# A graph layer on one core: the second one-hot tile ahead of the scalar products, and the weights' release at the sum

## The chip, the cores and the metric

The kernel runs on one core of a Trainium2 chip. The metric is the time of one execution on the device in microseconds (us); lower is better. A change of about half a per cent is the least that a measurement of this kernel tells from none.

## What is computed

A graph layer with a residual. Nodes: N = 12500 of 160 features (64 scalars, 32 vectors of 3). Edges: E = 200000, sorted by target. Cut to what matters here:

```
h  = relu(layernorm(x))
x1s, x1v = linear maps of h, scaled by node attributes        # the gathered table, 12500 x 160
weight = silu(edge_length_embedded @ W_fc1) @ W_fc2           # per edge, 192 numbers: w0 w1 w2 w3
gs, gv = x1s[edge_src], x1v[edge_src]                         # gather by source
mid0a = w0 * gs * e_s
mid0b = w3 * (sum over c of gv * e_v) / sqrt(3)
mid1a = w1 * gs * e_v                                         # 3 components
mid1b = w2 * gv * e_s                                         # 3 components
agg = segment_sum([mid0a, mid0b, mid1a, mid1b], edge_dst) / 4 # 384 numbers per node
out = x + linear maps of agg and of h
```

The draw of the targets (12500 times the square of a uniform number, sorted) puts many edges on the first nodes and ever fewer on later ones, so windows of 128 nodes change rarely at the start of the edge list and often at its end.

## The kernel before

A first part (118 us) normalizes the nodes, writes the table x1 to memory and works out in which window of 128 nodes each tile of edges falls. Then comes the edge loop, with which this text deals. Edges go in tiles of 128 (one edge per partition), 1568 tiles with the padding; two tiles are a pair, two pairs a quad, two quads a body. There are 784 pairs and 196 bodies. The engines run their own loops and meet by semaphores:

- POOL (GpSimd) issues the gathers, one indirect DMA per tile (L411), two per pair, into a ring of 4 pairs (G). Ahead of each pair it takes one credit of `g_free`. The indices are read from SBUF (`idx`).
- PE (TensorE): the first map of the edge lengths (L864, bank_a), the second map (L882, bank_b, four instructions per pair, three pairs ahead), and the sum of nodes: per tile a one-hot matrix (`hot`) times the products (`prod`), 128x384, into bank_c (L967, two instructions per tile). Ahead of a pair's two tile sums it takes `prod_ready`; the first one's end gives `prod_free`.
- ACT (ScalarE): silu (L459) and the scaled weights (L484): eight instructions per pair, from bank_b times the edge's four attributes into the ring `wts` of 4 pairs. Ahead of each pair it takes `w_ready` from PE and `wts_free` from DVE.
- DVE (VectorE): for each pair it waits for both gathers and for `wts_ready`, and makes the 128x384 products and the one-hot tiles of the pair ahead.
- SP loads indices, lengths and attributes.

At a window change the sums of the closed window are copied out (ACT), turned and mapped (PE, L940 and L930), carried over (L921), and DVE makes one more one-hot tile (L710) and adds up the output (L719, L721, L725, L726).

DVE has two forms of the pair. The last 112 bodies run `pair` (L776 to L786, L739), which the change leaves alone. The first `EARLY` = 84 bodies (336 pairs) run `spread_pair`, which issues, in this order: `dot` (L754, gathered vectors times weights, 128x192), the first one-hot tile of the pair ahead (L743), the vector products (L757), the sum over components (L762, a reduction of `dot`), two scalar products (L765, 128x256 each, one per tile), and the second one-hot tile (L743 again), whose end gives `prod_ready`. L743 is the helper `make_hot_tile` and stands for both tiles. `wts_free` is given by the second L765.

```
act.sem_inc(wts_free, BP)           # on ACT, ahead of the loop; BP = 4
```

Of the kernel before, what the change touches and what calls it, by code (L numbers as in the profile page):

```python
# [8 lines left out]
ALU = mybir.AluOpType  # L9
ACT = mybir.ActivationFunctionType  # L10
AX = mybir.AxisListType
# [19 lines left out]
BT = BQ * QT  # L31
BP = BT // 2
# [23 lines left out]
def gnn_kernel(nc, x, dst_u, dst_t, src_q, attr_q, len_T, nv, wn_in, w, out):  # L56
# [7 lines left out]
    with ctx:  # L64
# [3 lines left out]
        def sem(name):  # L68
            return ctx.enter_context(nc.semaphore(name))
# [137 lines left out]
        wts_free = sem("wts_free")  # L207
        dot_done = sem("dot_done")
        prod_ready = sem("prod_ready")
# [14 lines left out]
        def take(eng, s, n=1):  # L224

            eng.wait_ge(s, n).then_inc(s, -n)  # L226
# [3 lines left out]
        def passes(eng):  # L230

            eng.wait_ge(row_loaded, 16)
            return eng.value_load(row[0:1, 2 * QUADS:2 * QUADS + 1], min_val=1, max_val=NB)

        def quads(eng, table, quad, between, early=None, turn=None):

            reps = passes(eng)
            words = [eng.alloc_register(f"quad_word{s}") for s in range(BQ)]  # L240
            win = eng.alloc_register("window")
            eng.reg_mov(win, 0)

            def enter():
                eng.reg_add(win, win, 1)
                return eng.snap(win, min_val=1, max_val=NB - 1)

            def window():
                return eng.snap(win, min_val=0, max_val=NB - 1)

            def body(g, one):
                for s in range(BQ):

                    def fetch():
                        eng.reg_load(words[(s + 1) % BQ],
                                     row[0:1, bass.ds(g * BQ + (table * QUADS + s + 1), 1)])

                    one(s, g, eng.snap(words[s]), enter, window, fetch)

            with eng.Fori(0, reps) as rep:  # L260
                eng.reg_load(words[0], row[0:1, table * QUADS:table * QUADS + 1])
                with eng.If(rep > 0):
                    between(enter)
                    eng.nop()
                loops = [(0, BODIES, quad)] if early is None else [(0, EARLY, early), (EARLY, BODIES, quad)]
                for first, end, one in loops:
                    if first:
                        turn()
                    eng.addr_align(BLOCK, max_nops=4)
                    with eng.Fori(first, end) as g:  # L270
                        body(g, one)
# [145 lines left out]
        def _(act):  # L417
# [52 lines left out]
            nc.scalar.activation(fold[96:128, 0:192], bank_o[96:128, 0:192], ACT.Copy)  # L470
            nc.scalar.activation(fold[:, 192:448], bank_o[:, 192:448], ACT.Copy).then_inc(fold_done, 1)

            act.sem_inc(wts_free, BP)
            act.sem_inc(out_stored, 16)
            act.sem_inc(xw_loaded, 16)

# [62 lines left out]
            late = act.alloc_register("late_windows")  # L539
# [15 lines left out]
                if s == 0:  # L555
                    act.reg_mov(late, 0)

            quads(act, 1, quad, lambda enter: act.reg_mov(late, 1))
            act.drain().then_inc(attr_free, 1)
            act.drain().then_inc(b_free, 1)  # L560
            for k in range(NB, NB + 5):
# [13 lines left out]
        def _(dve):  # L575
# [155 lines left out]
            def entered(k, col, window):  # L731
                carried(col, window)
                with dve.If(k > 3):
                    output((k - 4).with_bounds(min_val=0, max_val=NB - 1),
                           dve.snap(k & 1).with_bounds(min_val=0, max_val=1))
                    dve.nop()

            def make_hot(n, cols):
                return nc.vector.tensor_tensor(hot[:, n], iota_f[:].unsqueeze(1).to_broadcast([P, 2, P]),  # L739
                                               rel[:, cols].unsqueeze(2).to_broadcast([P, 2, P]), ALU.is_equal)  # L740

            def make_hot_tile(n, j, col):
                return nc.vector.tensor_scalar(hot[:, n, j, :], iota_f[:], rel[:, col], None, ALU.is_equal)  # L743

            def spread_pair(s, h, g, round_):


                n = s * 2 + h
                ahead = (n + 1) % BP
                for j in range(2):  # L750
                    dve.wait_ge(gathered[n * 2 + j], round_)
                take(dve, wts_ready)
                gv = G[:, n, :, S:D].rearrange("p j (c u) -> p j c u", c=3)
                nc.vector.tensor_tensor(dot[:, h], gv, wts[:, n, :, 1:4, S:MID], ALU.mult).then_inc(dot_done, 1)  # L754
                take(dve, prod_free)
                make_hot_tile(ahead, 0, bass.ds(g * BT + (n * 2 + 2), 1)).then_inc(g_free, 1)
                op = nc.vector.tensor_tensor(prod[:, n, :, 1:4, S:MID], gv,  # L757
                                             wts[:, n, :, 0:1, S:MID].to_broadcast([P, 2, 3, V]), ALU.mult)
                if h:
                    op.then_inc(idx_free, 1)  # L760
                take(dve, dot_done)
                nc.vector.tensor_reduce(prod[:, n, :, 0, S:MID], dot[:, h].rearrange("p j c u -> p j u c"),  # L762
                                        AX.X, ALU.add)
                for j in range(2):
                    op = nc.vector.tensor_tensor(prod[:, n, j, :, 0:S], wts[:, n, j, :, 0:S],  # L765
                                                 G[:, n, j, 0:S].unsqueeze(1).to_broadcast([P, 4, S]), ALU.mult)
                op.then_inc(wts_free, 1)
                make_hot_tile(ahead, 1, bass.ds(g * BT + (n * 2 + 3), 1)).then_inc(prod_ready, 1)

            def pair(s, h, g, round_):  # L770
                n = s * 2 + h
# [35 lines left out]
            def between(enter):  # L807
                nc.vector.tensor_scalar(rel[:], rel[:], -float(P), None, ALU.add)
                dve.drain()
                make_hot(0, slice(0, 2))  # L810
                entered(enter(), slice(TILES - 1, TILES), slice(NB, NB + 1))
# [6 lines left out]
            def spread_quad(*a):  # L818
                quad_of(spread_pair, *a)

            def last_rows_free():
                dve.drain().then_inc(g_free, 1)

            quads(dve, 0, quad, between, spread_quad, last_rows_free)
            for k in range(NB, NB + 4):
                output(k - 4, k % 2)
# [268 lines left out]
```

## Time and profile before

| | |
|---|---|
| time of the runs | 2202.78, 2203.66, 2212.04 us (median 2203.66) |
| the profiled execution, its own time | 2209.9 us |
| its span | 2208.1 us |
| granted TensorE clock, mean | 0.995 of full speed |
| window changes (L710) in the first loop and behind it | 18 and 79 |
| first gather | 118 us |
| POOL's 672 gathers for the 336 pairs of the first loop | 118 to about 1002 us |
| the second loop, 448 pairs | to about 2190 us |
| busy share PE / PEld / DVE / ACT / POOL | 96 / 66 / 80 / 84 / 72% |

PE is the matmul itself, PEld the load of weights, DVE VectorE, ACT ScalarE, POOL GpSimd. "Idle before" is the time without busy work ahead of an instruction, with what ended it: "issue" means that the engine waited for nothing that the profile shows, and an engine's name with q means its own sequencer. The busy time of POOL does not hold the time between two gathers.

### The profile page before, as it was taken

The numbers are of one execution on the slowest core, as the hardware profiler recorded it, in microseconds if no ns is written. First come the engines' busy times: TensorE is split into PE (matmuls) and PEld (weight loads), VectorE is DVE, ScalarE is ACT, GpSimd is POOL, SyncE is SP. The second block draws the span as 40 slices with busy tenths as digits, with TensorE's granted clock in tenths as the row PEclk, the third lists the DMA queues.
The fourth block names the chain that finished last, engine by engine and source line by source line (L and its number), as shares of the span: only waits on it lengthen the run. The fifth ranks groups of instructions, "written<-read, shape, count | busy, mean of one in ns | idle before, by whom it ended". The sixth has DMA issues, their size and how long they took to land. (4 is left out here: it accounts for less than half of the span.)

```text
span 2208.1 us, 64956 instructions
## 1 busy us (share of the span) xinstructions
PE 2121.9 (96%) x9843; PEld 1466.8 (66%) x9844; DVE 1762.2 (80%) x5847; ACT 1845.1 (84%) x7080; POOL 1594.2 (72%) x1595
## 2 busy tenths in 40 slices
PE   7989999999999999999999999999999999999998
PEld 7966556666666666666666666666666666676776
DVE  8947777887787787878878888788788788888887
ACT  5878888888888888888888888888888888888886
POOL 1057777777777777777777777777777777777775
PEclk9989999999999999999999999999999999999999
DMA  6522222222222232323332333333333333333333
GB/s 186 158 66 69 71 68 70 72 72 69 72 73 72 71 75 72 74 74 78 75 77 74 77 77 77 79 77 80 76 81 79 78 79 80 83 79 80 80 83 68
DMA packets 252615, 176.77 MB, mean 80 GB/s; under 512 B 147565, under 2 KB 223062, under 8 KB 252590
## 3 DMA queue, kind: packets, MB, share of 16 engines
q0 software_dynamic: 75792, 129.45, 22.1%
q1 hardware_dynamic: 147936, 30.87, 7.0%
q10 hardware_dynamic: 28862, 16.16, 2.5%
q8 instruction: 11, 0.18, 0.0%
q14 instruction: 14, 0.11, 0.0%
HBM read 160.24 MB, written 16.05 MB: 80 GB/s over the span
## 5 line engine op out<-in xcount | busy, mean ns | idle before, releaser
L411 POOL DMA_INDIRECT G<-x_table,idx x1568 | 1584.3, 1010 | 528.5 <-issue 346.5
L484 ACT ACTIVATE work<-bank_b,attr 128x96 f32<-128x96 f32 x6272 | 1509.4, 396 | 315.1 <-ACTq L226 292.5
L967 PE MATMUL bank_c<-work 128*128 128x384 f32 x3136 | 1184.3, 498 | 33.7 <-PEq L226 30.5
L967 PEld LDWEIGHTS bank_c<-work 128*128 128x128 f32 x3136 | 550.0, 190 | 338.8 <-issue 151.1
L882 PEld LDWEIGHTS bank_b<-wfc,hid 128*128 128x128 f32 x3148 | 543.0, 190 | 241.8 <-issue 102.6
L882 PE MATMUL bank_b<-wfc,hid 128*128 128x192 f32 x3148 | 649.1, 329 | 17.5 <-PEq L226 14.9
L782 DVE TENSOR_TENSOR work<-work,G 128x256 f32<-128x256 f32 x896 | 338.3, 418 | 0.0
L776 DVE TENSOR_TENSOR dot<-G,work 128x192 f32<-128x192 f32 x448 | 159.5, 356 | 174.5 <-DVEq L226 154.5
L459 ACT ACTIVATE hid<-bank_a 128x512 f32<-128x512 f32 x394 | 278.2, 706 | 0.0
L754 DVE TENSOR_TENSOR dot<-G,work 128x192 f32<-128x192 f32 x336 | 120.1, 357 | 181.6 <-DVEq L226 166.8
L765 DVE TENSOR_TENSOR work<-work,G 128x256 f32<-128x256 f32 x672 | 252.9, 416 | 0.0
L864 PE MATMUL bank_a<-lens,wfc 64*128 64x256 f32 (+1 forms) x1574 | 226.5, 404 | 4.7 <-PEq L226 3.2
L743 DVE TENSOR_SCALAR work<-iota_f,rel 128x128 f32<-128x128 f32 x672 | 218.2, 325 | 12.2 <-DVEq L226 11.3
L739 DVE TENSOR_TENSOR work<-iota_f,rel 128x256 f32<-128x256 f32 x449 | 187.2, 417 | 9.6 <-DVEq L226 9.6
L864 PEld LDWEIGHTS bank_a<-lens,wfc 64*128 64x128 f32 x1574 | 139.2, 187 | 57.6 <-issue 50.4
L786 DVE TENSOR_REDUCE work<-dot 128x64 f32<-128x192 f32 x448 | 163.0, 364 | 0.0
L777 DVE TENSOR_TENSOR work<-G,work 128x192 f32<-128x192 f32 x448 | 158.2, 353 | 0.0
L762 DVE TENSOR_REDUCE work<-dot 128x64 f32<-128x192 f32 x336 | 122.6, 365 | 0.0
L930 PEld LDWEIGHTS bank_o<-fold,aggT 128*128 128x128 f32 x588 | 86.2, 190 | 49.7 <-issue 41.8
L757 DVE TENSOR_TENSOR work<-G,work 128x192 f32<-128x192 f32 x336 | 117.5, 350 | 0.0
L930 PE MATMUL bank_o<-fold,aggT 128*128 128x128 f32 (+1 forms) x588 | 95.2, 298 | 9.9 <-PEq L226 8.9
L847 PE MATMUL bank_c<-wn,work 128*128 128x128 f32 (+1 forms) x588 | 80.1, 275 | 0.0
(93 smaller groups left out, 861.2 us busy)
## 6 DMA issues: line engine op xcount, KB each, us to landing
G<-x_table,idx POOLq DMA_INDIRECT x1568
lens<-in_len_T SPq DMA_DIRECT2D x396, 20.0 KB
xw<-in_x ACTq DMA_DIRECT2D x98, 80.0 KB
out<-outs ACTq DMA_DIRECT2D x97, 80.0 KB
xin<-in_x SPq DMA_DIRECT2D x13, 560.0 KB, 5.7
x_table<-nodes SPq DMA_DIRECT2D x13, 560.0 KB, 3.4
idx<-in_src_q SPq DMA_DIRECT2D x396, 2.0 KB
attr<-in_attr_q SPq DMA_DIRECT2D x394, 8.0 KB
```

What stands on the lines that cost most here:

```text
L411: pool.indirect_dma_start(out=G[:, n, j, :], out_offset=None, in_=x1, in_offset=bass.IndirectOffsetOnAxis(ap=idx[:, s, h * 2 + j:h * 2 + j ...
L459: nc.scalar.activation(hid[:, s, :], bank_a[s][:], ACT.Silu).then_inc(hid_ready, 1)
L484: op = nc.scalar.activation(wts[:, r, j, c, :], bank_b[h][:, col:col + MID], ACT.Copy, scale=attr[:, s, 2 * h + j, c:c + 1])
L739: return nc.vector.tensor_tensor(hot[:, n], iota_f[:].unsqueeze(1).to_broadcast([P, 2, P]), rel[:, cols].unsqueeze(2).to_broadcast([P, 2, ...
L743: return nc.vector.tensor_scalar(hot[:, n, j, :], iota_f[:], rel[:, col], None, ALU.is_equal)
L765: op = nc.vector.tensor_tensor(prod[:, n, j, :, 0:S], wts[:, n, j, :, 0:S], G[:, n, j, 0:S].unsqueeze(1).to_broadcast([P, 4, S]), ALU.mult)
L782: op = nc.vector.tensor_tensor(prod[:, n, j, :, 0:S], wts[:, n, j, :, 0:S], G[:, n, j, 0:S].unsqueeze(1).to_broadcast([P, 4, S]), ALU.mult)
L786: nc.vector.tensor_reduce(prod[:, n, :, 0, S:MID], dot[:, h].rearrange("p j c u -> p j u c"), AX.X, ALU.add).then_inc(prod_ready, 1)
L864: return nc.tensor.matmul(bank_a[s][:, a:z], wfc1[h:h + HALF, :], lens[h:h + HALF, a:z], start=True, stop=True, skip_group_check=True)
L882: op = nc.tensor.matmul(bank_b[h][:, 2 * MID * j:2 * MID * (j + 1)], hid[:, s, P * (2 * h + j):P * (2 * h + j + 1)], wfc2[:], start=True, ...
L930: op = nc.tensor.matmul(to[:, :, f:f + width], aggT[:, P * c:P * (c + 1)], fold[:, at:at + 2 * width], start=c == 0, stop=True, skip_group ...
L967: op = nc.tensor.matmul(bank_c[:, bass.ds(q, 1), 0:FEAT].rearrange("p o f -> p (o f)"), hot[:, n, j, :], prod[:, n, j].rearrange("p c f -> ...
```

## The change

In the first loop DVE issues the second one-hot tile right behind the reduction and ahead of the two scalar products, and the second scalar product gives `prod_ready`. `wts_free` is given by the reduction; as the two scalar products of that pair still read the weights, the credit stands for the pair before it, and ACT starts with BP - 1 credits. At the turn from the first to the second loop DVE drains and gives the missing credit, and ACT takes one at the start of a second pass (there is one pass with this data).

```diff
@@ scalar
-            act.sem_inc(wts_free, BP)
+            act.sem_inc(wts_free, BP - 1)
...
-            quads(act, 1, quad, lambda enter: act.reg_mov(late, 1))
+            def between(enter):
+                act.reg_mov(late, 1)
+
+                take(act, wts_free)
+
+            quads(act, 1, quad, between)
@@ vector, spread_pair
                 nc.vector.tensor_reduce(prod[:, n, :, 0, S:MID], dot[:, h].rearrange("p j c u -> p j u c"),
-                                        AX.X, ALU.add)
+                                        AX.X, ALU.add).then_inc(wts_free, 1)
+                make_hot_tile(ahead, 1, bass.ds(g * BT + (n * 2 + 3), 1))
                 for j in range(2):
                     op = nc.vector.tensor_tensor(prod[:, n, j, :, 0:S], wts[:, n, j, :, 0:S],
                                                  G[:, n, j, 0:S].unsqueeze(1).to_broadcast([P, 4, S]), ALU.mult)
-                op.then_inc(wts_free, 1)
-                make_hot_tile(ahead, 1, bass.ds(g * BT + (n * 2 + 3), 1)).then_inc(prod_ready, 1)
+                op.then_inc(prod_ready, 1)
@@ vector, at the turn
             def last_rows_free():
                 dve.drain().then_inc(g_free, 1)
+                dve.drain().then_inc(wts_free, 1)
```

On DVE, the first pair of a body in the first loop stood before as follows (TENSOR_SCALAR is a one-hot tile, ISA a register or semaphore instruction, `work` the memory that holds `wts`, `prod` and `hot`):

```order
L754 TENSOR_TENSOR dot<-G,work 128x192
L743 ISA
L743 TENSOR_SCALAR work<-iota_f,rel 128x128
L757 TENSOR_TENSOR work<-G,work 128x2x3x32
L762 TENSOR_REDUCE work<-dot 128x2x32
L765 TENSOR_TENSOR work<-work,G 128x4x64 x2
L743 ISA
L743 TENSOR_SCALAR work<-iota_f,rel 128x128
L255 ISA
L255 TENSOR_LOAD row
```

At the same place on DVE, with the change (lines have moved by 5 or 6):

```order
L760 TENSOR_TENSOR dot<-G,work 128x192
L748 ISA
L748 TENSOR_SCALAR work<-iota_f,rel 128x128
L763 TENSOR_TENSOR work<-G,work 128x2x3x32
L768 TENSOR_REDUCE work<-dot 128x2x32
L748 ISA
L748 TENSOR_SCALAR work<-iota_f,rel 128x128
L772 TENSOR_TENSOR work<-work,G 128x4x64 x2
L255 ISA
L255 TENSOR_LOAD row
```

The second one-hot tile, with its register instruction, has gone ahead of the two scalar products, which now stand last. The number of rows on DVE is the same.

## Rows read from the trace of the kernel before

**Rows 1.** The page's busy time: engine, us, share of the span, instructions.

```profile
PE 2121.9 (96%) x9843; PEld 1466.8 (66%) x9844; DVE 1762.2 (80%) x5847; ACT 1845.1 (84%) x7080; POOL 1594.2 (72%) x1595
```

**Rows 2.** Groups of instructions, 120 to 1007 us: busy, mean ns | idle before, releasers.

```profile
L411 POOL DMA_INDIRECT G<-x_table,idx x676 | 672.2, 994 | 216.3 <-issue 127.4 <-POOLq L226 86.8 <-DVE work L743 2.1
```

**Rows 3.** The line of the gathers, 200 to 1000 us; the longest of its waits, from the waits.

```profile
L411 POOL DMA_INDIRECT G<-x_table,idx x615: 942/946/1583, 198.8 to 998.9; - x154
...
POOL G L411 <- issue: 116.1, 381, 0.3
```

**Rows 4.** Stretches, the gathers alone: us, busy (count), PE clock, DMA share, GB/s.

```profile
118.00:1007.00 889.00, 672.58 (x677) 0.99 0.29 71
120.00:336.00 216.00, 158.39 (x161) 0.96 0.27 67
348.00:420.00 72.00, 54.36 (x58) 1.00 0.29 71
494.00:536.00 42.00, 32.31 (x32) 1.00 0.28 68
```

**Rows 5.** Timeline, quiet stretch, POOL and DVE: start, duration, line, operation [idle before].

```profile
361.01 0.95 POOL L411 DMA_INDIRECT G<-x_table,idx  x1 [0.30 <-issue]
361.27 0.36 DVE L754 TENSOR_TENSOR dot<-G,work 128x192 f32<-128x192 f32 x1 [0.51 <-DVEq L226]
...
362.01 0.37 DVE L762 TENSOR_REDUCE work<-dot 128x64 f32<-128x192 f32 x1
...
362.26 0.94 POOL L411 DMA_INDIRECT G<-x_table,idx  x1 [0.30 <-POOLq L226]
362.30 0.76 DVE L765 TENSOR_TENSOR work<-work,G 128x256 f32<-128x256 f32 x2
...
362.98 0.28 DVE L743 TENSOR_SCALAR work<-iota_f,rel 128x128 f32<-128x128 f32 x1
...
363.76 0.36 DVE L754 TENSOR_TENSOR dot<-G,work 128x192 f32<-128x192 f32 x1 [0.51 <-DVEq L226]
```

**Rows 6.** Timeline of PE in the same stretch.

```profile
361.01 1.13 PE L864 MATMUL bank_a<-lens,wfc 64*128 64x256 f32 x8
362.07 1.56 PE L967 MATMUL bank_c<-work 128*128 128x384 f32 x4
363.46 0.81 PE L882 MATMUL bank_b<-wfc,hid 128*128 128x192 f32 x4
364.12 1.45 PE L967 MATMUL bank_c<-work 128*128 128x384 f32 x4
```

**Rows 7.** Timeline of POOL and DVE in a disturbed stretch.

```profile
500.62 0.75 DVE L765 TENSOR_TENSOR work<-work,G 128x256 f32<-128x256 f32 x2
500.78 1.07 POOL L411 DMA_INDIRECT G<-x_table,idx  x1 [0.30 <-issue]
...
503.30 0.75 DVE L765 TENSOR_TENSOR work<-work,G 128x256 f32<-128x256 f32 x2
503.41 1.12 POOL L411 DMA_INDIRECT G<-x_table,idx  x1 [0.30 <-issue]
```

**Rows 8.** Timeline, seven us behind a window change.

```profile
677.90 1.57 POOL L411 DMA_INDIRECT G<-x_table,idx  x1 [0.30 <-issue]
677.90 0.75 DVE L765 TENSOR_TENSOR work<-work,G 128x256 f32<-128x256 f32 x2
```

**Rows 9.** Timeline: ACT's scaled weights of pairs 218 and 219; DVE's reduction of pair 216.

```profile
688.75 3.58 ACT L484 ACTIVATE work<-bank_b,attr 128x96 f32<-128x96 f32 x15 [1.33 <-ACTq L226]
...
689.04 0.36 DVE L762 TENSOR_REDUCE work<-dot 128x64 f32<-128x192 f32 x1
```

**Rows 10.** Timeline, a one-hot tile in the first part of a gather.

```profile
635.61 0.74 DVE L765 TENSOR_TENSOR work<-work,G 128x256 f32<-128x256 f32 x2
636.25 0.95 POOL L411 DMA_INDIRECT G<-x_table,idx  x1 [0.30 <-issue]
636.28 0.27 DVE L743 TENSOR_SCALAR work<-iota_f,rel 128x128 f32<-128x128 f32 x1
```

## The prediction

> **What bounds the kernel now.** I read the page first: PE is busy 96% of the span, ACT 84%, DVE 80%, POOL 72% [rows 1]. A reader would stop at PE. But the list of groups for the stretch of the first 84 bodies (120 to 1007 us, with 18 window changes) shows something that the shares hide [rows 2]: POOL's indirect gathers are busy for 672.2 us and idle for 216.3 us, together 888.5, where the stretch has 887 (a gather at its edge counts whole). The 72% leave out the 0.32 us (216.3 / 676) before each gather. As to what ends these pieces, all but 2.1 us of it is "issue" or POOL's own sequencer [rows 2], and the list of waits gives 0.3 us as the longest [rows 3]. So POOL never waits for anybody to free a buffer: it issues one gather behind the other, 0.95 + 0.30 = 1.25 us apart in the undisturbed case, 2.50 us for a pair of tiles, and everyone else follows that beat. The work of the others is smaller. DVE needs 361.27 to 363.26, 1.99 us, for a pair [rows 5]. PE goes from the tile sums of one pair to those of the next in 2.05 us (362.07 to 364.12, with four second maps in it), and the first maps take 1.06 us more in every fourth pair [rows 6]: 2.3 us a pair. Over 336 pairs that is 770 us, and some 2 us (an estimate: one more tile sum and the few small matmuls of a window) for each of 18 windows make it 806: 80 us under the stretch's 887.
>
> The question is then what a gather costs POOL. Its shortest and median are 942 and 946 ns, its longest 1583 [rows 3], its mean 994 [rows 2]. By the table of stretches the first loop holds 672.58 - 677 x 0.946 = **32.1 us of excess** [rows 4]. A part of it is the same without any window change: 158.39 - 161 x 0.946 = 6.1 us in 120 to 336. In 348 to 420 there is none, in 494 to 536 there are 2.0 us.
>
> **Where the excess comes from.** Compare the timelines of POOL and DVE, for a gather that takes 0.95 and ones that take more. In the quiet stretch DVE's reduction ends at 362.38 and its two products run from 362.30 on, while the gather starts at 362.26: no excess [rows 5]. In the disturbed stretch the gather of 500.78 starts while the first product (500.62, about 0.41 us long) is on its way; the product ends at 501.03 and the gather at 501.85, 0.82 us later. The gather of 503.41 meets the product of 503.30: it ends at 503.71, and 0.82 us later, at 504.53, the gather [rows 7]. In the catch-up behind a window the gather of 677.90 starts with the products: the second ends at 678.65, and the gather at 679.47, again 0.82 [rows 8]. Reading the two timelines row by row over the first loop (these three stand for 140), I find this distance, within 12 ns, at 139 of the 140 gathers that take 20 ns or more over 946; the instruction was one of the two products in 116 of them, dot in 11, the vector product in 6. So POOL wants something some 0.1 us after its start that a DVE instruction with two SBUF inputs holds to its end. A reduction there cost nothing in 182 cases. When the first product blocks, the second often goes ahead of POOL as well: 27 gathers of 1.42 to 1.58 us, 16 us of the 32.
>
> **Why it goes on.** DVE's dot starts 2.76 us after the start of its pair's second gather (361.01 to 363.76) [rows 5]: it waits for the landing. Undisturbed that is 0.25 us into the gather after next, dot to the reduction's end takes 1.11 us, and the products begin to execute 1.11 + 0.25 - 1.25 = 0.11 us into the following gather, just behind the critical 0.1. If that gather becomes longer by e, the next beat of POOL comes later by e but the landing doesn't, so the next products start at 0.11 - e and block in their turn, by 0.32 - e. The 1.07 and 1.12 are two such gathers in consecutive pairs [rows 7]: 0.12 + 0.17 is near 0.32, so 0.16 us per pair is lost until jitter ends it.
>
> **The change, part by part.** (1) The second one-hot tile moves from behind the products to between reduction and products, 336 times. It is TENSOR_SCALAR, 128x128, 0.2 us of DVE's time (its start at 362.98 lies 0.08 us ahead of the end of the products, 363.06, and its own end is 363.26) [rows 5]. Nothing is added: the pair stays 1.99 us, and prod_ready still comes at its end. What stands at the critical moment changes: reduction, then hot tile, and the products 0.2 us later, 0.31 us into the gather. They now block only if DVE is more than 0.2 us early, so a disturbance under 0.2 us dies out. (2) Of the 32.1 us, my count puts 20 (91 gathers) over 10.6 us behind the last window change, that is into self-sustained stretches (6.1 and 2.0 of them are the two stretches [rows 4]), and 13 (53 gathers) into the catch-up, where DVE runs without a pause. The first 20 I take as gone. In the catch-up the two products are still 0.67 of every 1.9 us, so POOL meets them as often; but cases like 677.90, where DVE was already in step and lost 0.63 us for being some 0.01 us early, go. I keep 10 of 13. **Sum: 20 + 3 = 23 us less.** The bounds are 0 (all of it comes back elsewhere) and 32. (3) The release of ACT's buffer moves from the products to the reduction of the following pair, and ACT has 3 credits for 4. ACT then may start pair n when reduction n-3 is through. Reduction 216 ends at 689.40, and the ninth of ACT's instructions beside it, the first of pair 219, starts about 690.55 [rows 9]: 1.15 us later, and that is the smallest distance of 320 pairs. Cost: nothing; it is covered by ACT's own wait for PE. The drain at the turn and the extra take of a second pass: one instruction each, under 0.5 us, and the second pass is not run with this data. (4) The remaining 112 bodies are untouched and begin 23 us earlier.
>
> The profiled execution took 2209.9 us, 6.2 over the median 2203.66. 2209.9 - 23 = 2186.9; against the median, **2181**.
>
> **Which operations hold the port** is where a rule bears. The rows: at a gather with a hot tile in execution just behind its first 0.1 us (the tile of 636.28 follows products that end at 636.35, 0.10 us into the gather of 636.25) there is no excess, 0.95 [rows 10]; of 28 such cases 23 have none and five 0.04 to 0.06. The Trainium skill (SBUF — State Buffer, "two separate sides") says that a DVE operation in a 2-port mode, or with two SBUF inputs against a GpSimd operation that reads SBUF, takes the shared pair for the whole instruction. For the two-input ones the trace agrees, at 0.41 us held; for the hot tile it mostly doesn't. By the rule alone the new place of the hot tile would be only half a cure; as a mechanism of this kernel that is rival (a).
>
> **The rivals.** (a) *The hot tile blocks too.* Then a disturbed gather costs 0.19 - e in its turn, 0.09 per pair for 0.16, and of the 20 us 12 stay: 11 less in all, 2193. Against it: the 23 of 28. 10%. (b) *No change.* PE at 96% or ACT takes the time that POOL no longer does, or the change has moved nothing that matters: 2204. For it: the busy shares. Against it: 348 to 420, where all engines hold 1.25 us per gather for 70 us [rows 4]. 14%. (c) *Slower: a new self-sustained state.* With the products 0.2 us later, an early DVE of 0.22 to 0.30 us again reproduces itself, now at e + e' = 0.52, 0.26 us per pair. It decides if the state holds over more than 44 / 0.26 = 170 of 336 pairs (32 us of old excess plus 11, half a per cent). At 220 pairs: 57 us for 32, 2229. For it: each window starts a new catch-up that passes through that place, and dot now follows the products directly. Against it: the band is 0.08 us wide where the old one had 0.29, and landings scatter by some 0.05. 7%. (d) Catch-up losses vanish as well, 30 less: 2174; inside the forecast's range.
>
> **The numbers.** Half a per cent, 11 us, is about what a measurement can tell. Forecast (15 to 32 us less, 2172 to 2189) 69%, (a) 10%, (b) 14%, (c) 7%. The range takes (a) and most of (b): 2169 to 2205. Faster by over 11 us: the forecast and a little of (a), 0.72. Within: 0.20. Slower: 0.08.
>
> **What would show it.** Right: the gathers' mean in the first loop falls from 994 to about 965 ns, none longer than 1.0 us in a row of pairs far from a window change; the first product starts 0.23 us or more after its gather; the second loop takes as long as before. Wrong: a mean over 985, gathers of 1.1 to 1.25 in every pair, POOL waiting over 0.3 us, or ACT waiting for the reduction.

## The result, and the profile after

The change made the kernel **slower**: 2234.79 us median (2226.35 to 2239.44, 4 runs) against 2207.48 us (2202.78 to 2212.04, 4 runs), ratio 1.012, 95% interval 1.0076 to 1.0163. Forecast were 2181 us, in a range of 2169 to 2205, and a gain. The profiled execution took 2231.8 us, 21.9 more than that of before.

The page's busy times answer [rows 1] and show nothing: PE, DVE and ACT do the same work in a longer span.

```profile
PE 2125.0 (95%) x9843; PEld 1465.8 (66%) x9844; DVE 1761.5 (79%) x5847; ACT 1850.3 (83%) x7080; POOL 1610.7 (72%) x1595
```

The group of the gathers over the first loop, 120 to 1021 us (busy, mean ns | idle before, releasers), answers [rows 2]:

```profile
L411 POOL DMA_INDIRECT G<-x_table,idx x672 | 689.1, 1025 | 253.2 <-POOLq L226 127.2 <-issue 124.7 <-DVE work L748 1.3
```

The mean has gone from 994 to 1025 ns; forecast were 965. The prediction's own sign of being wrong was a mean over 985. (The first gather falls into this stretch here, with the 40.5 us that POOL was idle ahead of it, which makes the idle time larger than before; by the list of waits POOL still never waits over 0.3 us between 200 and 1000 us.) The table of stretches, the gathers alone (us, busy, count, PE clock, DMA share, GB/s), answers [rows 4]:

```profile
118.00:1021.70 903.70, 689.12 (x672) 0.99 0.31 70
120.00:336.00 216.00, 158.90 (x165) 0.97 0.30 69
1021.70:2210.00 1188.30, 911.67 (x896) 1.00 0.34 78
```

Before, the same 672 gathers ended at 1001.1 us. Their usual duration is 949 ns in this trace and 946 in that of before, so the excess is 689.1 - 672 x 0.949 = 51.4 us, for 32.5 there by the same count. From the first gather's start to the last one's end the first loop took 901.8 us for 883.0: 19 us, which is the excess (18.9), 2.0 for the 3 ns and 2 less between gathers. It began 1.6 us later; the second loop took 1187.7 for 1188.8; the tail was 2.6 us longer. **All but 3 us of the 21.9 is in the first loop, and there in the gathers.** Without window changes (120 to 336) it even went the forecast way: 158.90 - 165 x 0.949 = 2.3 us of excess for 6.1.

How long the long gathers are tells more. Counted over the 672, from the rows of each timeline:

| excess of a gather | before | change | before, second trace | change, second trace |
|---|---|---|---|---|
| 0.02 to 0.28 us | 107, 15.8 us | 58, 6.8 us | 83, 11.0 us | 43, 5.2 us |
| 0.28 to 0.46 us | 3, 0.9 us | 48, 17.2 us | 1, 0.5 us | 33, 12.2 us |
| over 0.46 us | 27, 16.0 us | 42, 27.7 us | 19, 11.5 us | 34, 22.3 us |

(The second traces are e13 and e14 below.) The small disturbances were halved, as the margin of 0.2 us was to do. What was not forecast is the middle and the last row. One trace is one execution: the two of before differ by 10 us of excess and the two of the change by 12, so the difference between the kernels, 19 and 17 us, is known to some us only. Here is a stretch of them, POOL and DVE in the timeline of the change (start, duration, line, operation [idle before]):

```profile
797.50 0.36 DVE L760 TENSOR_TENSOR dot<-G,work 128x192 f32<-128x192 f32 x1 [1.06 <-DVEq L226]
797.57 1.12 POOL L411 DMA_INDIRECT G<-x_table,idx  x1 [0.30 <-issue]
...
798.72 0.76 DVE L772 TENSOR_TENSOR work<-work,G 128x256 f32<-128x256 f32 x2
798.99 1.31 POOL L411 DMA_INDIRECT G<-x_table,idx  x1 [0.30 <-issue]
800.50 0.36 DVE L760 TENSOR_TENSOR dot<-G,work 128x192 f32<-128x192 f32 x1 [1.02 <-DVEq L226]
800.60 1.08 POOL L411 DMA_INDIRECT G<-x_table,idx  x1 [0.30 <-issue]
...
801.71 0.75 DVE L772 TENSOR_TENSOR work<-work,G 128x256 f32<-128x256 f32 x2
801.98 1.31 POOL L411 DMA_INDIRECT G<-x_table,idx  x1 [0.31 <-issue]
803.50 0.36 DVE L760 TENSOR_TENSOR dot<-G,work 128x192 f32<-128x192 f32 x1 [1.03 <-DVEq L226]
803.59 1.08 POOL L411 DMA_INDIRECT G<-x_table,idx  x1 [0.30 <-issue]
```

Read the ends. The dot of 797.50 ends at 797.86 and the gather beside it at 798.69, 0.83 us later: the dot was in execution 0.1 us into the gather and held POOL off. The two products end at 799.48 and the gather of 798.99 at 800.30, 0.82 us later: POOL, refused at the first product (over by about 799.14), did not get in between the two and waited for the second as well, 0.36 us. The next dot comes 2.93 us after the start of its pair's second gather (797.57), 2.76 plus that gather's own 0.17, and so 0.1 us *ahead* of the gather of 800.60, and all begins anew. A pair takes 3.0 us (797.57 to 800.60 to 803.59) for 2.50. DVE idles for 1.0 us in each, so it isn't late: it is out of step.

Such a pair of gathers (0.28 to 0.46 behind one of 0.07 to 0.2) occurs 17 times in the first loop of the change and never in that of before. Counted more widely, as a gather that dot holds with the next one over 0.28 behind the products, there are 29 pairs with 21.5 us of the change's 51.4 (22 and 17.2 us in the second trace, none in either of before). By a working that no run tests, the products 0.2 us earlier would leave this state no hold: the first would be over before the gather's start and the second at 0.29 and not at 0.49, an excess of 0.17, after which the dot is no longer early enough to hold POOL (that takes over 0.235).

The other half of it is that the second product went ahead of the waiting POOL. It does not always. In the trace of before, at 907 us, the first product also ended 0.15 us into a gather:

```profile
906.88 0.75 DVE L765 TENSOR_TENSOR work<-work,G 128x256 f32<-128x256 f32 x2
907.14 0.97 POOL L411 DMA_INDIRECT G<-x_table,idx  x1 [0.30 <-issue]
```

The first product (0.41 us) ends at 907.29 and the gather at 908.11, 0.82 us later: POOL got in between the two. Counted over the first loop, for every first product that ended 0.10 to 0.45 us into a gather:

| trace | such gathers | also held by the next instruction | excess of those | ended before 0.30, and held by the next |
|---|---|---|---|---|
| before | 82 | 27 | 16.0 us | 1 of 30 |
| before, second (e13) | 40 | 20 | 11.9 us | 2 of 10 |
| e1 (order of before) | 28 | 23 | 14.1 us | 0 of 4 |
| change | 77 | 73 | 35.7 us | 51 of 54 |
| change, second (e14) | 57 | 57 | 28.7 us | 42 of 42 |
| e2 | 91 | 90 | 43.7 us | 65 of 66 |
| e3 (one-hot tile between) | 42 | 0 | 0 | 0 of 24 |

"The next" is the second product, and in 12 of the change's 73 dot behind it as well. These gathers hold 19.7 and 16.8 us more in the change than in before, which is all that its first loop lost (18.9 and 16.9).

### The profile page after: what moved, and what is told of

The parts are those of the page before. It is cut to its first block and busy times, and to the rows that moved or that the text cites. A ratio compares the mean times of both kernels' runs of the same rounds, so it can differ in the third digit from the quotient of the medians.

```text
span 2230.0 us, 64957 instructions
## 1 busy us (share of the span) xinstructions
PE 2125.0 (95%) x9843; PEld 1465.8 (66%) x9844; DVE 1761.5 (79%) x5847; ACT 1850.3 (83%) x7080; POOL 1610.7 (72%) x1595
## 5 line engine op out<-in xcount | busy, mean ns | idle before, releaser
L411 POOL DMA_INDIRECT G<-x_table,idx x1568 | 1600.8, 1021 | 529.6 <-issue 343.4
L889 PE MATMUL bank_b<-wfc,hid 128*128 128x192 f32 x3148 | 649.5, 329 | 17.5 <-PEq L226 14.9
L748 DVE TENSOR_SCALAR work<-iota_f,rel 128x128 f32<-128x128 f32 x672 | 212.4, 316 | 10.3 <-DVEq L226 9.5
L928 PE MATMUL bank_c<-work,hotx 128*128 128x384 f32 x194 | 78.9, 488 | 1.1 <-issue 0.6
```

The costliest lines, as they stand in the source:

```text
L411: pool.indirect_dma_start(out=G[:, n, j, :], out_offset=None, in_=x1, in_offset=bass.IndirectOffsetOnAxis(ap=idx[:, s, h * 2 + j:h * 2 + j ...
L889: op = nc.tensor.matmul(bank_b[h][:, 2 * MID * j:2 * MID * (j + 1)], hid[:, s, P * (2 * h + j):P * (2 * h + j + 1)], wfc2[:], start=True, ...
```

## The experiments

In each the excess is that of the first 672 gathers over their usual 946 or 949 ns, in one profiled execution; the ratio is that of the runs. All are made on one of the two kernels.

**e1: the credits alone.** Products first again, everything else as in the change.

```diff
-                make_hot_tile(ahead, 1, bass.ds(g * BT + (n * 2 + 3), 1))
                 for j in range(2):
                     op = nc.vector.tensor_tensor(prod[:, n, j, :, 0:S], wts[:, n, j, :, 0:S],
                                                  G[:, n, j, 0:S].unsqueeze(1).to_broadcast([P, 4, S]), ALU.mult)
-                op.then_inc(prod_ready, 1)
+                make_hot_tile(ahead, 1, bass.ds(g * BT + (n * 2 + 3), 1)).then_inc(prod_ready, 1)
```

> The order of before (products, then the second one-hot tile), with the credits of the change: wts_free given by the reduction, 3 credits on ACT, the extra drain at the turn. Theory A (the order alone makes the gathers longer: POOL waits for a product, the second product goes ahead of it): the time of before, ratio 0.997 to 1.003, excess of the first loop's 672 gathers over the shortest usual one some 33 us, as before. Theory B (ACT starts later and everything behind it): slower by 1%, as the change.

Measured: 2206.06 us against 2204.66, ratio 1.0012 (0.9998 to 1.0027); excess 21.3 us. The credits cost nothing, the loss is the order's. Why the excess is below 33 is the question of e13.

**e2: the one-hot tile another place earlier,** ahead of the reduction; the products stand where the change has them.

```diff
+                make_hot_tile(ahead, 1, bass.ds(g * BT + (n * 2 + 3), 1))
                 take(dve, dot_done)
                 nc.vector.tensor_reduce(prod[:, n, :, 0, S:MID], dot[:, h].rearrange("p j c u -> p j u c"),
                                         AX.X, ALU.add).then_inc(wts_free, 1)
-                make_hot_tile(ahead, 1, bass.ds(g * BT + (n * 2 + 3), 1))
```

> The second one-hot tile still one place earlier, ahead of the reduction: the products stand where the change has them (0.31 us into the gather), but a reduction and not a one-hot tile is in execution ahead of them when POOL asks. Theory A (the two products as a chain reproduce the disturbance, e + e' = 0.86 us): still slower than before, ratio 1.005 to 1.015, excess 42 to 52 us. Theory C (the one-hot tile holds the port at POOL's moment and opens the chain): excess falls to 15 to 25 us, ratio 0.99 to 0.997.

Measured: 2227.54 us, ratio 1.0108 (1.0082 to 1.0135), excess 53.4 us, the pair of gathers described above 21 times. As slow as the change, as Theory A has it (the excess is 1.4 us over its range): a one-hot tile just ahead of the products is not what costs. The second product followed the first ahead of POOL in 90 of 91 cases, though a reduction stands directly ahead of the first, as in before.

**e3: the one-hot tile between the two products.**

```diff
                 for j in range(2):
                     op = nc.vector.tensor_tensor(prod[:, n, j, :, 0:S], wts[:, n, j, :, 0:S],
                                                  G[:, n, j, 0:S].unsqueeze(1).to_broadcast([P, 4, S]), ALU.mult)
+                    if j == 0:
+                        make_hot_tile(ahead, 1, bass.ds(g * BT + (n * 2 + 3), 1))
```

> The second one-hot tile between the two products. Theory A: the first product meets POOL as in before, but the second is no longer right behind it, so the gathers of 1.42 us and more nearly vanish (27 in before, over 60 in the change) and the excess is 15 to 25 us, ratio 0.990 to 0.998. If the second product gets ahead of POOL whatever stands between: excess over 33 us, ratio 1.0 or more.

Measured: 2207.68 us, ratio 1.0015 (1.0000 to 1.0030), excess 29.1 us. Gathers over 0.46 us fell to 14, but 26 between 0.28 and 0.46 came, and the pair of gathers 7 times. A miss: the gain did not come. Yet not because the first product was followed by more: where it held POOL, POOL got in behind it, ahead of the one-hot tile, in 42 of 42 cases. What came in its place is the tile itself, when it is in execution as the gather starts:

```profile
590.52 0.29 DVE L748 TENSOR_SCALAR work<-iota_f,rel 128x128 f32<-128x128 f32 x1
590.65 1.31 POOL L411 DMA_INDIRECT G<-x_table,idx  x1 [0.30 <-issue]
590.71 0.42 DVE L771 TENSOR_TENSOR work<-work,G 128x256 f32<-128x256 f32 x1
```

The tile ends at 590.81, 0.16 us into the gather, the second product follows and ends at 591.13, and the gather ends 0.83 us behind that, at 591.96. Of 38 one-hot tiles of e3 in execution from before 0.06 to after 0.15 us of a gather, 34 held it to their end, and in 32 the two-input instructions behind them held it too.

**e4 and e7: before, with a delay ahead of the dot,** a memset of 128x1 and one of 128x128 (into a spare tile; the diff is e7's).

```diff
                 take(dve, wts_ready)
+                nc.vector.memset(agg_pad[:, 0:128], 0.0)
```

> Before, with one small memset (128x1) ahead of each pair's dot in the first loop, 0.05 to 0.15 us: the products start later into the gather (0.16 to 0.26 for 0.11 us). Theory A (the phase of the products against the gather decides): small disturbances die out, excess 12 to 25 us for 33, ratio 0.990 to 0.997. If DVE's own time counts: 336 x 0.1 = 34 us slower, ratio 1.015.

> Before, with a memset of 128x128 ahead of each dot, a delay of 0.2 to 0.3 us for 0.1. Theory A: products start 0.24 to 0.34 us into the gather; single disturbances die out even better (excess 8 to 15 us), but behind a chain the state of the change can start, and DVE catches up more slowly: ratio 0.993 to 1.002. If more delay is simply better: below 0.994.

Measured: e4 2195.91 us, ratio 0.9959 (0.9938 to 0.9981), excess 12.0 us. e7 2188.84 us, ratio 0.9927 (0.9902 to 0.9951), excess 8.4 us and not one gather over 0.28. The delay is smaller than expected: the median start of the first product moved from 0.04 us into its gather (before's first trace; 0.10 in its second) to 0.12 (e4) and 0.15 (e7). The first loop of e7, the gathers alone:

```profile
118.00:979.20 861.20, 646.16 (x672) 0.99 0.32 73
```

e4 came out as expected. e7's excess did too, but its ratio lies just under Theory A's 0.993, on the side of "more delay is simply better". Adding work to DVE 336 times makes the kernel faster, by 9 and 14 us: evidence that DVE's work does not set the pace here and POOL's refusals do.

**e10: the same memset at the end of the pair,** behind the last one-hot tile.

```diff
                 make_hot_tile(ahead, 1, bass.ds(g * BT + (n * 2 + 3), 1)).then_inc(prod_ready, 1)
+                nc.vector.memset(agg_pad[:, 0:128], 0.0)
```

> Before, with the same memset of 128x128 behind the last one-hot tile of each pair and not ahead of the dot: DVE has the same time added, but its phase against POOL is not moved, since the dot waits for the landing. Phase theory: no gain, ratio 0.998 to 1.005, excess 28 to 40 us. If DVE's being slower is what helps: the gain of the memset ahead of the dot, ratio 0.990 to 0.995.

Measured: 2190.29 us, ratio 0.9956 (0.9936 to 0.9975), excess 9.3 us. **A miss, and it goes against the phase as the only cause of the gain.** The dot still starts 0.245 us behind the landing, and the products' median place is the 0.11 of e1; but only 3 gathers are over 0.46 us long, for 23 in e1. Most of the difference lies in the 10.6 us behind each window change, where DVE runs without a pause: 6.1 us of excess for e1's 15.1, elsewhere 3.5 for 6.3. There the memset changes the step by which DVE closes up, and what stands between one pair's last one-hot tile and the next dot. Which of the two helps wasn't tried.

**e5 and e9: the change, with the same two delays.**

> The change, with one small memset (0.1 us) ahead of each dot. Theory A: behind a gather that was long by e, the products block the next one until the second product's end, e' = 0.86 + 0.1 - e; the band is far wider than the 0.1 us of delay, so the state goes on and costs a little more per pair. Still slower than before, ratio 1.005 to 1.02, excess 40 to 65 us. Theory D (the in-step phase of the change lies at a bad place, a shift mends it as it did for before): ratio 0.99 to 0.998.

> The change with the memset of 128x128 ahead of each dot (products some 0.13 us later). Theory E, formed from the trace of the change: its costly state is a cycle in which the dot, early by the 0.36 us that the gather before was long, blocks one gather (+0.13) and the products, late by that, block the next until the second product's end (+0.36). It needs the dot in execution 0.1 us into the gather, early by over 0.235 us plus the delay; with 0.13 of delay 0.36 is just at the edge. So the cycle becomes rare: pairs of a gather of +0.28 to 0.46 behind one of +0.07 to 0.2 fall from 16 to under 5, ratio 0.995 to 1.005. Theory A (any band under 0.86 us reproduces itself): stays slower, ratio over 1.007.

Measured: e5 2213.03 us, ratio 1.0052 (1.0034 to 1.0069), excess 31.3 us in an execution at the lower end of its runs (2199.95), the pair of gathers 9 times. e9 2197.88 us, ratio 0.9992 (0.9973 to 1.0010), excess 23.3 us, the pair 5 times. For e5 the ratio lies at the low end of Theory A and the excess under its 40 us, so neither theory is met; for e9 the ratio is Theory E's and the pairs are 5, where it had under 5. A delay of 0.03 to 0.14 us takes back 0.7% and 1.3%, where the change had lost 1.2%. That fits the cycle with the dot, which needs the dot early by 0.235 us plus the delay, where 0.36 is what it gets; a state that any disturbance below 0.86 us keeps up would have stayed. It is a fit and not a proof: what a later dot changes besides was not separated.

**e6: order of before, the two products in one instruction** of 128x512.

```diff
+                nc.vector.tensor_tensor(prod[:, n, :, :, 0:S], wts[:, n, :, :, 0:S],
+                                        G[:, n, :, 0:S].unsqueeze(2).to_broadcast([P, 2, 4, S]), ALU.mult)
```

> The order of before, with the two products as one instruction (128x512): the same work, 0.1 us less of DVE per pair. Theory A (what is held to its end behind POOL's moment decides, and two in a row act as one): a met gather always waits for all of it, up to 0.6 us; excess 45 us or more for 33, slower, ratio 1.005 to 1.015. If a second product is no part of it: the excess stays at 25 to 35 us, ratio 0.995 to 1.002.

Measured: 2203.26 us, ratio 1.0005 (0.9991 to 1.0020), excess 28.8 us. Theory A is missed: a piece of 0.68 us that always holds POOL to its end was expected to cost 45 us and more; the number of gathers over 0.46 went from 27 to 31 only, and the pair of gathers does not occur. So the length of the held piece alone does not make the change's loss; in the order of before its state does not reproduce itself. (That one instruction leaves POOL no gap and yet costs nothing more was not followed up.)

**e8: before, both products as a copy of the weights** with one input (TENSOR_SCALAR; the gathered scalars are left out).

```diff
-                    op = nc.vector.tensor_tensor(prod[:, n, j, :, 0:S], wts[:, n, j, :, 0:S],
-                                                 G[:, n, j, 0:S].unsqueeze(1).to_broadcast([P, 4, S]), ALU.mult)
+                    op = nc.vector.tensor_scalar(prod[:, n, j, :, 0:S], wts[:, n, j, :, 0:S], 1.0, None, ALU.mult)
```

> Order of before; the two products of the first loop are replaced by a copy of the weights (TENSOR_SCALAR times 1, one input, same 128x256 each), so the gathered scalars are left out of them. Theory A (two SBUF inputs hold POOL off): the first loop's excess falls from 33 to under 8 us, what is left is by dot and the vector product. If any DVE instruction holds POOL off to its end: 20 us or more stay.

Measured: 2179.8 us in one execution, excess 4.6 us. That is the expected number, but it does not show the reason. 43 gathers were still over 0.02 us long, and a copy held POOL like a product: of the 12 copies in execution from before 0.06 to after 0.15 us of a gather, all 12 held it to their end, as all 88 such products did in before. What fell is how often one stood there. The copy takes 0.29 us for 0.42, so it is over sooner, and the next gather is disturbed less; how much of the fall is the missing input and how much the shorter time, e8 does not separate.

**e13 and e14: before and the change, traced again on one chip,** with **e15 and e16: the change with the second or the first product alone as such a copy.**

> The kernel before, unchanged, for a trace on the chip of the next three. If the landing of a gather is 50 ns and more later there than in the first trace, the products stand later too (0.1 us into the gather for 0.04) and the first loop's excess is 18 to 28 us for 33; if it is 33 again, the landing does not matter.

> The change, unchanged, on the same chip. The cycle needs an early dot and not the landing's exact place: excess 40 us and more, 10 or more pairs with a gather of +0.28 to 0.46 behind one of +0.07 to 0.2, and 15 us and more above before there.

Measured: 2207.7 and 2220.45 us, excess 22.5 and 39.4 us. The first loops, the gathers alone, before and then the change (usual durations 949 and 946 ns):

```profile
118.00:993.30 875.30, 660.19 (x672) 0.99 0.32 72
```

```profile
118.00:1007.10 889.10, 675.07 (x672) 0.99 0.31 71
```

The gathers landed 2592 ns after their start in both, for 2534 in the first trace of before, and before's products stood at 0.10 us and not at 0.04: part of its 33 us is likely that trace's own landing (e13 came out as expected, but two executions differ in more than the landing). Each of the four is one execution; another of before on the chip of e13 took 2199.51 us. The change still has 17 us more, all of it in gathers over 0.28 us, the pair of gathers 11 times for none.

> The change, with the second product replaced by a copy of the weights (one input; the gathered scalars are left out of it, and it takes 0.13 us less). Chain theory: the first product alone holds POOL, its end comes too early to reproduce the disturbance, excess of the first loop under 15 us. If the first product or the one-hot tile ahead of it sustains the state: 30 us and more.

> The change, with the first product replaced by a copy of the weights (one input, gathered scalars left out). Chain theory: at POOL's moment no two-input instruction is in execution in the state of the change, excess under 15 us. If a one-input instruction holds POOL as well and the second product goes ahead behind it: 30 us and more.

Measured: excess 33.2 and 32.5 us (2218.88 and 2207.6 us). Both lie below 39.4, and the pair of gathers has gone (1 and 0), but the chain theory's 15 us are missed by far. The timeline of e15 says why:

```profile
884.61 0.36 DVE L768 TENSOR_REDUCE work<-dot 128x64 f32<-128x192 f32 x1
884.89 0.28 DVE L748 TENSOR_SCALAR work<-iota_f,rel 128x128 f32<-128x128 f32 x1
885.08 0.42 DVE L771 TENSOR_TENSOR work<-work,G 128x256 f32<-128x256 f32 x1
885.08 1.44 POOL L411 DMA_INDIRECT G<-x_table,idx  x1 [0.30 <-issue]
885.41 0.28 DVE L773 TENSOR_SCALAR work<-work 128x256 f32<-128x256 f32 x1
```

The gather starts with the first product and ends at 886.52. The one-input copy ends at 885.69: 0.83 us earlier, the same distance. So the copy went ahead of the waiting POOL and held it off as the second product does. 75 gathers of e15 end 0.82 us behind the end of such a copy. In e16, where the first is the copy, 73 end so behind the second product. So neither product alone can be made harmless by taking one input away.

**e11, e12, e17 and e18: how far the memset carries.** e12 is a wider memset (128x224); e11, e17 and e18 keep the first loop's order, with the 128x128 memset, for 120, 156 and 194 of the 196 bodies.

> Before with a memset of 128x224 ahead of the dot, some 0.1 us more delay than with 128x128. Phase theory: the products have a margin of 0.25 us and more, excess under 10 us as with 128x128; DVE catches up more slowly, so the time is the same or a little longer: ratio 0.990 to 0.997. If it is the dot's phase and not the products' that helped: under 0.990.

> Before with the memset of 128x128 ahead of the dot, and the first loop's order kept for 120 bodies and not 84. If what is lost to POOL's waits in the pairs 337 to 480 comes back as well: 5 to 10 us under the same at 84, ratio 0.986 to 0.991. If there PE sets the pace, as it needs 2.3 us a pair and some 2 us a window, every few pairs: nothing more, ratio 0.991 to 0.996.

> Before with the memset of 128x128 ahead of each dot, and the first loop's order for 156 of 196 bodies. 84 bodies gave 0.9927 and 120 gave 0.9899 on two chips. If POOL's waits are still what is lost there: ratio 0.980 to 0.988. If PE with its windows sets the pace behind body 120: 0.988 to 0.995.

> The same with 194 bodies. If POOL's waits count to the end: below the time with 156 by 5 us or more. If DVE, which has 0.1 to 0.2 us more work per pair here and 2.2 us per window, or PE sets the pace: above it by 5 us or more.

Measured: e12 2188.89 us, 0.9953 (0.9936 to 0.9969), excess 13.2. e11 2177.34 us, 0.9899 (0.9867 to 0.9931). **e17 2173.77 us, 0.9870 (0.9847 to 0.9893), the fastest version of this study:** it beats both kernels. e18 2176.57 us, 0.9876 (0.9853 to 0.9898), not told apart from e17. As expected came e11, e17 and the ratio of e12 (its excess is over the 10 us of its theory); e18 took neither of its two ways. The traces say where it comes from: the 288 gathers of bodies 85 to 120 have 8.6 us of excess in e11 and 8.5 in e17, for 17.5 in before and 19.7 in e7, and take 370 us for 377 and 381; those of bodies 121 to 156 have 13.0 in e17 for 18.7 in e11. So POOL's refusals cost time in these bodies too; behind body 120 the gain is small, and the runs of e11 and e17 do not tell it from none. But e11, e17 and e18 bring two things at once into the bodies behind the 84th, the order of `spread_pair` and the memset. No run has the order alone there, so their gain over e7 is not the memset's by proof.

## Why the prediction was wrong

- **The bound (POOL's gathers, issued without a pause, 1.25 us apart): right.** The whole loss lies in their durations; extra DVE work (e4, e7) makes the kernel faster and the list of waits shows no longer wait of POOL. (Two of its side sums are off: PE's needs are 814 us by their own terms and not 806, and 91 and 53 long gathers are 144, where its count is 140. Neither moves the forecast.)
- **Where the excess comes from: right in its main part.** The distance of 0.82 us to a DVE instruction's end holds in every trace, and of 88 products in execution from before 0.06 to after 0.15 us of a gather in before all 88 held it, of 73 reductions none. **But "a one-hot tile mostly doesn't hold POOL off" was a reading of cases where POOL had already got in.** In before itself, of the 16 one-hot tiles with that place 5 held the gather to their own end, 0.17 to 0.19 us into it, which costs no more than 0.04 to 0.06 us; the other 11 were not done before 0.26 us, and the gather lost nothing by them. In e15 a one-input TENSOR_SCALAR behind a two-input one holds it to its end, in e3 the one-hot tile does (34 of 38). The Trainium skill (SBUF — State Buffer, "two separate sides") says so of 2-port modes; I let 23 harmless rows of 28 speak against it, and in the rows of e15 the trace agrees with it, though no trace shows the mode. Rival (a), built on it, didn't come true as it stood, though, since a one-hot tile ahead of the products is not what costs (e2).
- **The margin of 0.2 us: right for small disturbances.** Gathers of up to 0.28 us excess fell from 107 to 58 (83 to 43 on one chip).
- **The step that failed is the sum of part (2), "20 + 3 = 23 us less".** It took a met gather to cost what the first product's end gives, with the second ahead of POOL in a third of the cases, as before (27 of 82), and asked only whether a *small* disturbance reproduces itself. In the change the second product, in 12 cases with the dot behind it, went ahead of POOL in 73 of 77 (57 of 57 in the second trace), and those gathers have 35.7 us of excess for 16.0 (28.7 for 11.9). The large disturbances so made (0.36 us and more) are outside the margin, and with the dot they form the cycle that costs 0.49 us per pair. So 19 us were added where 23 were to go.
- **Rival (c) had the sign and its place, not its price:** a self-sustained state with the products 0.2 us later, but counted with one product (0.26 us a pair, in a band 0.08 us wide) and without the dot. With both, 0.49 us a pair is what the rows show, and far fewer pairs than 170 suffice: 29 pairs of gathers hold 21.5 us. Given 7%, it was weighed by the narrow band, which left the chain out.
- **The credits at no cost: right** (e1).
- **The second loop begins earlier, otherwise the same: right in that it is the same,** 1187.7 for 1188.8 us.

**What stays open:** why POOL, refused once, gets in between the two products in the order of before and hardly ever in that of the change. The place in the gather is not the answer: with the first product over 0.10 to 0.30 us into it, the second went ahead in 1 of 30 cases in before, 2 of 10 in e13 and none of 4 in e1, but in 51 of 54 in the change and 65 of 66 in e2. The place matters too: over 0.30 to 0.45 us in, it went ahead in 26 of 52, 18 of 30 and 23 of 24 in the order of before. And where most of the change's cases lie, 0.10 to 0.20 (45 of 45 passed), the order of before has only 8 in its three traces, none of them passed. Nor is it the one-hot tile directly ahead of the products, since e2 has a reduction there. What DVE has behind the products and which of them gives a semaphore also differ, and no run takes these alone. Open is too why a memset at the end of the pair helps (e10), and so how much of e7's gain is phase.

## What to carry to other kernels

Where one engine issues without a pause and another follows its beat, an instruction's cost depends on where it stands against that beat; before moving one, compute the phase of everything behind it for a large disturbance as well as for a small one, and look for a state that leads back to itself. Count the cost both ways, with all instructions that stand back to back as one piece and with the first alone: who was refused once may be refused by each of them. And try the idle time: a memset of 128x128 in an engine with slack was worth 0.7%, and together with the first loop's order in more bodies 1.3%, where the reordering lost 1.2%.

## What the runs showed of the hardware that was not expected

- An indirect gather on POOL takes 946 ns undisturbed. If one of DVE's products, with two SBUF inputs, is in execution from before 0.06 to after 0.15 us of it, it ends 0.82 us behind that product's end (88 of 88 in before); a reduction there cost nothing (0 of 73).
- A one-input TENSOR_SCALAR holds the gather off too, when it is there as the gather starts (12 of 12 copies in e8, 34 of 38 one-hot tiles in e3) or follows a two-input instruction directly (1.44 us for 0.95 in e15).
- POOL, refused by one product, was passed by the next as well in 73 of 77 cases in one order of DVE's instructions and in 27 of 82 in the other.
- The landing of a gather differs between executions or chips by 60 to 80 ns (medians 2534, 2592, 2608 ns from its start). In before's two traces it was 2534 and 2592 ns, and the excess 32.5 and 22.5 us. That the one makes the other is likely and not shown.
- Behind the landing, DVE's dot starts 0.245 us later, in every trace without a memset ahead of it.
